# Own gather of a graph network from a two-part float32r table: four own chunks for three groups instead of four, with part of the one-hot tiles on ScalarE

**Profiler page.** How to read it: one execution, slowest core, us unless ns; L and a number is a source line. 1 busy time by engine, 2 the same in 40 slices (tenths; PEclk the granted TensorE clock), 3 DMA queues, 4 the chain that set the end, 5 groups by cost and what they waited for, 6 DMA issues and landing times.

```text
span 2418.2 us, 53352 instructions
## 1 busy us (share of the span) xinstructions
PE 2048.1 (85%) x15850; PEld 1454.0 (60%) x15850; DVE 1360.8 (56%) x4220; ACT 967.6 (40%) x1698; POOL 1676.6 (69%) x1772
## 2 busy tenths in 40 slices
PE   2898888888888887899888989988988778989985
PEld 2565555555555555655555555555555568888885
DVE  2755555555555542565555555555553557767775
ACT  1444444444444442344444444444443423222222
POOL 3677777777777775477777777777777267767762
PEclk8899999999999999899999999999998889999998
DMA  5343333333333333433333333333333212212111
GB/s 139 96 102 101 102 102 102 102 103 102 103 101 99 102 101 88 114 98 101 100 102 102 103 102 102 103 101 99 102 102 101 52 49 51 52 46 50 49 46 46
DMA packets 156163, 218.73 MB, mean 90 GB/s; under 512 B 73955, under 2 KB 107609, under 8 KB 155950
## 3 DMA queue, kind: packets, MB, share of 16 engines
q0 software_dynamic: 56272, 115.27, 19.3%
q1 hardware_dynamic: 92638, 98.41, 14.3%
q10 hardware_dynamic: 7168, 4.09, 0.8%
HBM read 207.48 MB, written 10.12 MB: 90 GB/s over the span
## 4 chain that ended last, share of the span: by engine, by line
POOL 38%; issue 28%; PE 23%; DVE 4%; DMA 3%; ACT 3%; POOLq 1%; DVEq 0%; SPq 0%; ACTq 0%
POOL gat L542 38%; PE ps L756 7%; PE ps L765 7%; PE ps L694 2%; PE ps L602 2%; PE ps L685 2%; PE ps L608 1%; PE ps L614 1%; DMA gat<-dst_row 1%; DMA gat<-p_dram,idx 1%; ACT lhs L936 1%; ACT lhs L939 1%; DMA cbase_dram<-cint 0%; DVE node_a L1307 0%; PE ps L661 0%
## 5 line engine op out<-in xcount | busy, mean ns | idle before, releaser
L542 POOL DMA_INDIRECT gat<-p_dram,idx x1422 | 1347.6, 948 | 470.8 <-issue 428.8
L685 PE MATMUL ps<-node_a,x 128*128 128x512 bf16 x2400 | 743.8, 393 | 5.7 <-issue 5.7
L1326 DVE TENSOR_TENSOR msg<-ps,gat 128x512 f32<-128x512 f32 (+1 forms) x404 | 252.0, 627 | 654.7 <-DMA gat<-p_dram,idx 563.7
L1307 DVE TENSOR_SCALAR node_a<-ps,row_id 128x512 bf16<-128x512 f16 x1200 | 486.9, 476 | 27.7 <-PE ps L668 17.4
L685 PE MATMUL ps<-node_a,adj 128*128 128x512 bf16 x1200 | 468.5, 390 | 0.0
L602 PEld LDWEIGHTS ps<-rhs,lhs 96*128 96x128 f32 x3232 | 401.4, 196 | 72.7 <-ACT lhs L939 45.2
L602 PE MATMUL ps<-rhs,lhs 96*128 96x128 f32 x3232 | 405.4, 280 | 42.0 <-ACT lhs L939 42.0
L542 POOL DMA_INDIRECT gat<-z_dram,idx x328 | 314.9, 960 | 172.5 <-issue 104.8
L685 PEld LDWEIGHTS ps<-node_a,x 128*128 128x128 bf16 x2400 | 228.2, 100 | 292.9 <-issue 69.0
L608 PE MATMUL ps<-msg,hot 128*32 128x130 f32 (+1 forms) x3232 | 171.8, 286 | 183.2 <-ACT msg L969 179.5
L964 ACT ACTIVATE msg<-msg 128x512 f32<-128x512 f32 x202 | 127.5, 631 | 381.0 <-DVE msg L1326 380.4
(11 more groups left out here) (164 smaller groups left out, 1988.3 us busy)
## 6 DMA issues: line engine op xcount, KB each, us to landing
dbc<-dst_row SPq DMA_DIRECT2D x202, 256.0 KB
lhs<-eaT SPq DMA_DIRECT2D x202, 128.0 KB
gat<-p_dram,idx POOLq DMA_INDIRECT x1422
rhs<-q_dram SPq DMA_DIRECT2D x202, 32.0 KB
gat<-z_dram,idx POOLq DMA_INDIRECT x328
idx<-src_g SPq DMA_DIRECT2D x243, 4.0 KB
p_dram<-node_a ACTq DMA_DIRECT2D x12, 256.0 KB
q_dram<-node_b SPq DMA_DIRECT2D x12, 256.0 KB, 3.5
```

The costliest lines, as they stand in the source:

```text
L542: return pool.indirect_dma_start(out=out_, out_offset=None, in_=table, in_offset=bass.IndirectOffsetOnAxis(ap=index, axis=0))
L685: mm = nc.tensor.matmul(ps_own, p_part[k][:, t, :], shot[j % 2][:, t - t0, :, :].rearrange("p j e -> p (j e)"), start=(t == 0 and k == 0), ...
L1307: last = V.tensor_scalar(shot[j % 2][:, t - t0, :, :].rearrange("p j e -> p (j e)"), ps_ids, row_id[:, t:t + 1], None, ALU.is_equal)
L1326: V.tensor_tensor(msg[s][:, c0:c1, 0:P], ps_pre(s, h)[:, 0:(c1 - c0) * P].rearrange("p (c f) -> p c f", f=P), gat[s][:, c0:c1, :], ALU.add ...
```

**Old kernel.**

| What | us |
|---|---|
| measured time, median of 3 | 2421.6 |
| profiled execution, its own time | 2420.01 |
| its span | 2418.2 |
| TensorE busy in the span | 2048.1 (85%) |
| GpSimd busy | 1676.6 (69%) |
| VectorE busy | 1360.8 (56%) |
| ScalarE busy | 967.6 (40%) |
| line 542, GpSimd, gathers from P, 1,422 of them | 1347.6, idle before them 470.8 |
| line 685, TensorE, own products, 2,400 + 1,200 | 743.8 + 468.5 |
| line 1307, VectorE, own one-hots, 1,200 | 486.9 |

**Reference program.**

```python
h = x
for _ in range(2):
    edge_input = concat([h[src], h[dst], edge_attr], axis=-1)      # 128 + 128 + 32
    m_ij = relu(edge_input @ We1 + be1) @ We2 + be2
    h = h + segment_sum(m_ij, dst, num_segments=N)
x = layernorm(x + h + bias)
deg  = segment_sum(concat([edge_weight, 1]), dst_with_loops)       # 1 for each added loop
norm = dinv[src] * ew * dinv[dst]                                  # dinv = deg ** -0.5
y = relu(segment_sum((x @ W1.T)[src] * norm, dst) + bias1) + x
out = layernorm(x + y)
```

**Change tried.** The table P is kept in SBUF as two float32r parts instead of three bf16 parts: the high part is P with its 12 low bits cleared, the low part the rest. An own batch, still 512 columns, now serves three groups: groups 2 to 99 have one own chunk, and every third of them two. The 25 one-hot tiles of a batch are float32r, made in six parts through a ring of 13 tiles; the last tile of each part is made by ScalarE with two activations (Abs of the difference, Relu of 1 minus it), for which it first copies the ids from PSUM to SBUF. The other 19 stay on VectorE. Two parts are made and multiplied in each group, where it was one part of 6 or 7 tiles. The placement one-hot of a group is one VectorE instruction instead of two. The buffers of the parts and the one-hots lie over those of the node tables, as before.

```diff
-BATCHES = (NG - 5) // 4
-OWN_AT = CH - 1
-PARTS4 = [(0, 6), (6, 6), (12, 6), (18, 7)]
+CYCLE = 6
+OWN_FROM = 2
+BATCHES = (NG - OWN_FROM) // 3
+OWN_LAST = NG - 1
+PARTS6 = [(0, 4), (4, 4), (8, 4), (12, 4), (16, 4), (20, 5)]
+RING = [0, 4, 8]
+LOWER = -4096
+BY_ACT = 1
...
+        under = ExitStack()
+        node_a, node_b, x1 = [under.enter_context(nc.sbuf_tensor(n, [P, TILES, P], f32)) for n in ("node_a", "node_b", "x1")]
+        adj = under.enter_context(nc.sbuf_tensor("adj", [P, HI, 2 * CH * CW], f32))
+        under.close()
+        shot = sb("shot", [P, 13, 4 * P], f32r)
+        p_hi = sb("p_hi", [P, TILES, P], f32r)
+        p_lo = sb("p_lo", [P, HI, P], f32r)
...
-        p_part = [a[:, 0:HI * P // 2] for a in (x1[:, :, :].rearrange("p t f -> p (t f)"),
-                                                x1[:, :, :].rearrange("p t f -> p (t f)")[:, HI * P // 2:],
-                                                adj[:, :, :].rearrange("p t k -> p (t k)"))]
-        p_part = [a.bitcast(bf16).rearrange("p (t f) -> p t f", t=HI) for a in p_part]
-        shot = [a.rearrange("p t f -> p (t f)").bitcast(bf16).rearrange("p (t j e) -> p t j e", j=4, e=P)
-                for a in (node_a[:, 0:12, :], node_a[:, 12:26, :])]
-        rest = node_b
...
+        def shot_tile(k, t):
+            return shot[:, RING[k % 3] + t - PARTS6[k][0], :]
...
-        def is_own(g):
-            return type(g) is not int or 3 <= g < NG - 2
-
-        def gathered(g):
-            return CH - 1 if is_own(g) or g == NG - 1 else CH
+        def own_chunks(g, r):
+            if type(g) is int and not OWN_FROM <= g < OWN_LAST:
+                return []
+            return [CH - 2, CH - 1] if (r - OWN_FROM) % 3 == 2 else [CH - 1]
+
+        def gathered(g, r):
+            if type(g) is int and g == NG - 1:
+                return -(-(EDGES - (NG - 1) * GE) // P)
+            return CH - len(own_chunks(g, r))
...
-                        for i in range(4):
-                            col = own_ids[:, bass.ds(q * 4 + 3 + i, 1)].to_broadcast([P, P])
-                            tr = nc.tensor.transpose(ps_ids[:, i * P:(i + 1) * P], col, ident16[:, :])
+                        for n in range(4):
+                            col = own_ids[:, n // 3, bass.ds(q * 3 + OWN_FROM + n - n // 3, 1)].to_broadcast([P, P])
+                            tr = nc.tensor.transpose(ps_ids[:, n * P:(n + 1) * P], col, ident16[:, :])
                         tr.then_inc(ids_turned, 1)
 
-                    def own_part(j, q):
-                        done = batch(p, q) * 4 + j
+                    def own_part(k, q):
+                        done = batch(p, q) * 6 + k
                         pe.wait_ge(shot_made, done + 1)
-                        if j == 3 and not (type(q) is int and q == BATCHES - 1):
+                        pe.wait_ge(ahot_made, done + 1)
+                        if k == 4 and not (type(q) is int and q == BATCHES - 1):
+                            pe.wait_ge(shot_made, done + 2)
                             turn_ids(q + 1)
-                        if j == 0:
+                        if k == 0:
                             if not (p == 0 and type(q) is int and q == 0):
                                 pe.wait_ge(own_copied, batch(p, q))
                             if type(q) is int and q == 0:
-                                pe.wait_ge(part_left, 2 * len(QUADS) * (p + 1))
-                                pe.wait_ge(part_cut, 2 * len(QUADS) * (p + 1))
-                        t0, n = PARTS4[j]
+                                pe.wait_ge(part_less, p + 1)
+                                pe.wait_ge(part_cut, len(QUADS) * (p + 1))
+                        t0, n = PARTS6[k]
                         for t in range(t0, t0 + n):
-                            for k in range(3):
-                                mm = nc.tensor.matmul(ps_own, p_part[k][:, t, :],
-                                                      shot[j % 2][:, t - t0, :, :].rearrange("p j e -> p (j e)"),
-                                                      start=(t == 0 and k == 0), stop=(t == HI - 1 and k == 2))
+                            for table in (p_hi, p_lo):
+                                mm = nc.tensor.matmul(ps_own, table[:, t, :], shot_tile(k, t),
+                                                      start=(t == 0 and table is p_hi),
+                                                      stop=(t == HI - 1 and table is p_lo))
                         mm.then_inc(own_mm, 1)
...
+                            if h == 1 and own:
+                                pe.wait_ge(own_copied, batch(p, q) + 1)
+                            last = pre_products(s, h, [(c, u if c == CH - 1 else 3) for c in own] if h else ())
                             last.then_inc(pre_mm, 1)
...
+                        def keep_ids(q):
+                            act.wait_ge(ids_turned, batch(p, q) + 1)
+                            nc.scalar.copy(ids_row[:, :], ps_ids).then_inc(ids_in_row, 1)
+                            act.wait_ge(ids_in_row, batch(p, q) + 1)
+
+                        def own_tile(k, q):
+                            done = batch(p, q) * 6 + k
+                            if not (p == 0 and type(q) is int and q == 0 and k < 3):
+                                act.wait_ge(own_mm, done - 2)
+                            if not (type(done) is int and done == 0):
+                                act.wait_ge(ahot_made, done)
+                            t = sum(PARTS6[k]) - 1
+                            nc.scalar.activation(away[:, :], ids_row[:, :], ACT.Abs, bias=row_neg[:, t:t + 1]
+                                                 ).then_inc(ahot_away, 1)
+                            act.wait_ge(ahot_away, done + 1)
+                            nc.scalar.activation(shot_tile(k, t), away[:, :], ACT.Relu, bias=1.0, scale=-1.0
+                                                 ).then_inc(ahot_made, 1)
...
+                            q = making(i, r)
+                            if r % 3 == 1 and q is not None and not (type(q) is int and q == BATCHES - 1):
+                                keep_ids(q + 1)
                             if type(g) is not int or g < NG - 1:
-                                one_hots(g + 1, 1 - s, k + s)
-                            if j == 3 and q is not None:
-                                act.wait_ge(own_mm, batch(p, q) * 4 + 4)
+                                one_hots(*ahead(i, r))
+                            q = making(i, r)
+                            if (r + 1) % 3 == 2 and q is not None:
+                                act.wait_ge(own_mm, batch(p, q) * 6 + 6)
                                 nc.scalar.copy(own_rows[:, :, :], ps_own.rearrange("p (j e) -> p j e", e=P)
                                                ).then_inc(own_copied, 1)
+                            if type(g) is not int or g < NG - 1:
+                                q = making(*ahead(i, r))
+                                k = (r + 2) % 3 * 2
+                                if q is not None:
+                                    own_tile(k, q)
+                                    own_tile(k + 1, q)
...
-                for h in range(2):
-                    last = V.tensor_scalar(spot[s][:, h, :], iota_row[:, :],
-                                           spot_col[:, bass.ds(g, 1), h], None, ALU.is_equal)
-                return last
+                return V.tensor_tensor(spot[s][:, :, :], iota_row[:, :].unsqueeze(1).to_broadcast([P, 2, W]),
+                                       spot_col[:, bass.ds(g, 1), :].rearrange("p a h -> p (a h)").unsqueeze(2
+                                                                             ).to_broadcast([P, 2, W]), ALU.is_equal)
...
                     def table_parts():
-                        base = 2 * len(QUADS) * p
-                        dve.wait_ge(q_out, 16 * len(QUADS) * (p + 1))
+                        base = len(QUADS) * p
+                        bits = [a[:, :, :].bitcast(i32) for a in (node_a, x1)]
+                        for q, (t0, n) in enumerate(QUADS):
+                            n = min(n, HI - t0)
+                            dve.wait_ge(p_copied, 13 * p + (t0 + min(4, TILES - t0)) // 2)
+                            V.tensor_single_scalar(bits[1][:, t0:t0 + n, :], bits[0][:, t0:t0 + n, :], LOWER,
+                                                   ALU.bitwise_and).then_inc(part_left, 1)
                         for q, (t0, n) in enumerate(QUADS):
                             n = min(n, HI - t0)
                             dve.wait_ge(part_cut, base + q + 1)
-                            V.tensor_tensor(rest[:, t0:t0 + n, :], node_a[:, t0:t0 + n, :], p_part[0][:, t0:t0 + n, :],
-                                            ALU.subtract).then_inc(part_left, 1)
-                        for q, (t0, n) in enumerate(QUADS):
-                            n = min(n, HI - t0)
```

(194 more changed lines are left out.)

17 lines of the change are left out of this document (8 added, 9 removed).

**Estimate beforehand.** GpSimd's gather issue was taken to bound passes 0 and 1: 2421.6 us less 87 us for 70 gathers gives 2334, and 4 us for stalls makes 2338 us, between 2324 and 2385.

**Outcome.** Faster: a run takes 3.5% less time than it did.

The changed kernel takes 2340.41 us (median of 4 runs, 2335.52 to 2341.94), against 2422.39 us for four runs of the kernel before: a ratio of 0.9653, 95% interval 0.9629 to 0.9677, 82 us less. The profiled execution took 2341.94 us, its span is 2340.3 us.

What follows compares the result with a forecast made beforehand.

Steps and rivals of the forecast that it cites:

- 70 gathers less at 1.248 us each: GpSimd's issue in passes 0 and 1: 676 gathers a pass instead of 711, 70 x 1.248 = 87 us less.
- 4 us allowed for stalls: Allowance for stalls from the near 9 us chain in one group of three, which two buffers should even out.
- a float32r product of 512 columns: TensorE's own products: 16.7 float32r for a group replace 18.75, at an equal rate of some 0.215 us apart.
- the slower case: TensorE: float32r product passes the array twice, 0.43 us; groups of 10.5 us, near 2770 us; slower by over 0.5%: 0.10.
- 0.4 us shorter in a group: TensorE at an equal product rate: 16.7 float32r products for a group instead of 18.75 save 0.4 us.
- VectorE's tiles "as before": VectorE in each group: it makes 6.3 one-hot tiles for a group, as before.
- 6.8 us for a group: ScalarE: 3.9 us busy, plus 2.5 for two tiles at two 0.632 us activations each, plus 0.4 for two copies a batch.
- some 7 us of a group of 8.3: TensorE's load: 1.43 us of waiting in a group before, 7.3 us of work, against a mean group of 8.3 us.
- a chain near 9 us: One group of three: own-row copy ahead of ScalarE's tiles and relu makes near 9 us, which two buffers should even out.
- the start of a pass as it was: Start of each pass: left unchanged in the forecast, with no time added or taken.

**Why the prediction was right, and which of its terms were off.**

The prediction was 2338 us, from 70 gathers less at 1.248 us each and 4 us allowed for stalls; 2340.4 was measured.

- **The cause: fewer gathers.** GpSimd's issue of the indirect gathers set the pace before the change, 1.248 us each with no wait but the issue itself, and it does so after it (the chain of waits from 400 to 650 us is gathers and issue to over 99%). The change takes 70 of 1,422 gathers away, 87 us, and 82 us came off. With the 70 gathers put back and everything else left as changed the kernel took 2420.5 us against 2340.4: 80 us come back (some 75 by the ratios to the kernel before). So the gain is the gathers, not the shorter work on TensorE; against the kernel before, all the rest of the change together stands at a ratio of 0.9964 (0.9943 to 0.9985), some 0.4%, whose place in the trace was not isolated.
- **What the two-part float32r table is for.** The prediction took a float32r product of 512 columns to cost what a bf16 one does, 0.215 us. It costs 0.228 us, and so the slower case (a product that goes through the array twice, 0.43 us) did not happen. The table in two parts instead of three pays for the batch that comes every three groups instead of four: with a third product for each tile the kernel took 2693 us in one run, slower than before the change, and TensorE set the pace (a table of three bf16 parts at this rate of batches was not run). TensorE was forecast to get 0.4 us shorter in a group; it did not: 219 of 250 us at 8.74 us for a group were 7.6 us, 231 at 8.38 us are 7.7. The Trainium skill ("VectorE: DVE Perf Modes", section on the TRN2 errata) gives max(60, 6 + columns) cycles at 2.4 GHz for a product, 216 ns for 512 columns: at a granted clock of 0.99 to 1.00 of full speed the bf16 products agree with 0.215 us, and the float32r ones lie 6% above it.
- **The step that failed: VectorE's tiles "as before".** The prediction counted 6.3 one-hot tiles for a group on VectorE before and after and took that for the same load. The count was right and the price was not: a tile took 476 ns in bf16 and takes 742 ns in float32r, by the means; back to back seven of them took 2.83 us before and take 4.69 us now, 0.40 and 0.67 us each. VectorE went from 140 to 188 of 250 us. In the steady groups it cost nothing, since GpSimd's pace is longer still: even with all 25 tiles on VectorE, at 229 of 250 us busy, GpSimd issued its 200 gathers in 250 us, and that kernel took 2354.1 us, most of the difference at the start of the passes. The ids in PSUM stayed f16, the output became 32 bits wide. The Trainium skill ("VectorE: DVE Perf Modes", "What auto-detection actually checks" and "Why PSUM operands drop a tier") says that an operand from PSUM leaves one faster mode, which wants every tensor to be 16 bits wide. By that page's table of the TRN2 errata an instruction from PSUM takes 120 cycles and the columns, halved in that mode, at 0.96 GHz: an estimate of 0.39 and 0.66 us, and the traces agree with 0.40 and 0.67.
- **ScalarE was sized right in the sum.** 6.8 us for a group were predicted, and it is busy 199.3 of 250 us, 6.7 us of a group of 8.38. Its terms were less exact: the first activation of a tile took 717 ns where 632 was taken, and the rest of its work came out shorter.
- **The room behind GpSimd was judged too large.** The prediction saw TensorE work some 7 us of a group of 8.3, from one group in which it waited 1.43 us (over 400 to 800 us the wait ahead of the sums was 47.9 us for 46 groups, 1.04 us each), and gave the copy of the own rows, which stands ahead of ScalarE's tiles and relu, a chain near 9 us that the two buffers would even out. They do, but only just: with one gather less in each group the kernel took 2298.1 us, 42 us less instead of 247, and three groups then took 24.0 us instead of 25.0, one of 9.7 us and two of TensorE end to end at some 7.1. In pass 0 it is 24.7 for 25.1 (400 to 720 us). Some 2 to 4% of the pace is what is left before TensorE and ScalarE take it over.
- **Where 87 became 82.** 4 us were allowed for stalls in the groups with the copy, but the trace has no stall of GpSimd there; that the time came so near is in part luck. In the profiled executions pass 1 gave 42.2 of 43.7 us and pass 0 only 34.0. In pass 0 the gap before the third group's first gather grew from 10.29 to 12.06 us, and two more gaps of 2.10 and 1.47 us stand where the gap is 0.30; against before this is 4.7 us more. And 33 of the gathers in pass 0 took over 0.99 us, where 7 did, 4.8 us more; with the 70 gathers put back it was 12, and what lengthens them stays open. The prediction had left the start of a pass as it was. There 18 tiles at 0.40 us stood ahead of the first add, and now 19 at 0.67, 5 us or so more, but other work ahead of it became shorter: from the first piece of the table's parts to the first add VectorE took 18.0 us before and 20.0 now in pass 0, and 19.3 both times in pass 1, where the gap before the third group went from 10.95 to 10.15 us. That these tiles bear on the gap is shown by the kernel with all 25 tiles on VectorE and ahead of the first add: it was 14.84 and 14.83 us in the two passes. How much of the growth in pass 0 is theirs was not isolated.

**What to carry to other kernels.**

Find the engine whose instructions wait for nothing but their own issue, and count the instructions that a change takes from it: here that count alone gave the time to within some 6 us. Before counting on a further step of the same kind, take a piece of the bounding engine's work away without replacing it: the time that follows is the next bound, and here it came after 2 to 4%, although no other engine was over 92.5% busy. The chain behind the bound is longer than any engine's busy time, since the engines wait for each other in it. When a change alters a data type, price each engine that touches it again, since the same count of tiles cost VectorE 1.6 times as much while TensorE paid 6%.

**What the runs showed of the hardware beyond what was expected.**

- A float32r product of 128x512 starts 0.228 us after the one before it, a bf16 one 0.215 us; its weight load took 0.192 us against 0.098 in bf16, and it stayed hidden behind the product.
- The step of VectorE's output from bf16 to float32r, with the same f16 operand in PSUM, took the tile from 0.40 to 0.67 us, a factor of 1.65, whereas ScalarE's activation that writes float32r took 631 ns, about the same as its relu on float32 of that width (632 before, 621 after).
- Some gathers were issued more slowly after the change (61 of over 0.99 us in passes 0 and 1, and 20 before; the longest 4.13 us, and 3.29 before). What lengthens them was not tried. The Trainium skill ("GPSIMD Engine Reference", "1. Specifications") says that GpSimd shares its SBUF interfaces with VectorE, with contention from VectorE instructions in a 2-port performance mode or with two SBUF inputs; no run here shows whether that is the cause.
